# A decoder layer's cross-attention: one masked copy for values and sums, an earlier eviction, and another split of the row maxima

## The chip, the cores and the metric

The kernel runs on one core of a Trainium2 chip. A core has five engines, each with its own queue: TensorE (PE in the profile; its weight loads are PEld), VectorE (DVE), ScalarE (ACT), GpSimd (POOL) and SyncE (SP), which here only issues DMAs. The engines wait for one another through semaphores. The metric is the device time of one execution in microseconds (us). An interval or a change is called measurable for this kernel from about half a per cent on.

## The reference, cut to what matters

A post-norm decoder layer on x of [32, 112, 256] with a context of [32, 375, 128]: gated linear attention, then cross-attention, then a feed-forward network whose weights get an addition from the tokens; each ends in a residual and a layer norm. The change touches the cross-attention alone:

```python
qh = (q @ Wq + bq).reshape(B, LQ, HEADS, D_K).transpose(0, 2, 1, 3)    # 32 x 16 heads x 112 x 16
kh = (k @ Wk + bk).reshape(B, LKV, HEADS, D_K).transpose(0, 2, 1, 3)   # 32 x 16 heads x 375 x 16
vh = (v @ Wv + bv).reshape(B, LKV, HEADS, D_K).transpose(0, 2, 1, 3)
scores = jnp.einsum('bhqd,bhkd->bhqk', qh, kh) * scale
attn = jax.nn.softmax(scores, axis=-1)
out = jnp.einsum('bhqk,bhkd->bhqd', attn, vh)
return concat @ Wo + bo          # and then x = layernorm(x + this)
```

## The kernel before, in words

Three phases follow one another: the gated linear attention (GLA), the cross-attention (function `attention_phase`, which the change edits) and the feed-forward network. In the cross-attention one batch element b is one step (two of them, j = 0 and 1, make a pair p), and each step has 12 slots. The steps b = 4 to 23 come from a hardware loop over pairs; those before and behind are written out. The slots fix, on every engine, the order of the work; each engine goes through its own list and waits on semaphores.

- Scores: in each slot PE makes the transposed scores of four heads against 128 of the 375 keys into one of two PSUM banks (L1022), and ACT takes their exponential into one of six `PT` tiles (L1144). PE may overwrite a bank once the exponential of two slots before is done.
- Row maxima: the exponentials need the maximum of each row first. So PE also makes the scores untransposed, `row_scores` (L1009), for one or two heads at a time, two slots to two steps ahead, and DVE reduces them to their negated maximum `nm` (L1110). The 16 heads are cut into 11 groups g0 to g10 by the list `HEADS` (first head, number of heads); a group of two heads is a "pair" (two PSUM banks, one reduction of 112x750), a group of one a "single" (112x375). g0 to g3 are made in slots 8 to 11, g4 to g10 in slots 0 to 6. Before a group PE waits until the group two before it has been reduced: `after(pe, s["max_done"], a * GROUPS_OF + g - 1)`.
- In slot 7 PE waits for all 11 reductions and transposes `nm` (L1035).
- Weighting: in slots 1, 4, 7 and 10 PE multiplies three exponentials with the values (L987, `weigh`) into `pv_bank`. A row of ones beside the values gives the sums of the softmax. The heads of even units put their values in rows 0 to 15 of a group of 32 partitions and the sum in row 16; those of odd units have the sum in row 15 and the values in rows 16 to 31. The last weighting of step b-1 is in slot 1 of step b.
- Normalising the step before, b-1: ACT copies `pv_bank` to `aT` in slot 2 (L1149). DVE spreads the sums over each group's 32 partitions by two shuffles (`zb`, L1090) in slot 3 and merges those of odd units by a masked copy under `upper` (L1093); in slot 4 a second masked copy does the same for the values (L1095). ACT takes the logarithm of the sums in slot 4 (L1153) and the reciprocal as an exponential in slot 5 (L1157); DVE multiplies in slot 6 (`aN`, L1100), and PE projects with `wo` in slot 7 (L1057). Slots 8 to 11 have the residual and the layer norm.
- Feeding the steps to come: PE projects keys (slots 8 and 10, two steps to four ahead), queries (slot 5) and values (slots 2, 4, 6; `product` at L131 and L956); ACT evicts each piece one slot later (L1179, L1182, L1185); POOL splits keys and queries into three bf16 parts (L1208 to L1232), and SP writes them to DRAM and reads them back in stacked form as `KS` and `QS` (L889, L893). PE waits for that stack before g0, in slot 8 (L1004). The projection of a value piece waits for the eviction of the piece before (`prior`).

Of the kernel before, what the change touches and what calls it, by code (L numbers as in the profile page):

```python
# [44 lines left out]
def constants():  # L45

    f = np.float32
    ident = np.eye(128, dtype=f)
    mask = np.zeros((S, LEVELS, S), np.int32)
    for n in range(LEVELS - 1):  # L50
        for l in LEFT[n]:
            for r in RIGHT[n]:
                for lb in range(l[1]):
                    for rb in range(r[1]):
                        if lb == rb:
                            s0, t0 = l[0] + lb * l[2], r[0] + rb * r[2]
                            mask[s0:s0 + l[3], n, t0:t0 + r[3]] = 1
    s, t = np.arange(S)[:, None], np.arange(S)[None, :]
    mask[:, LEVELS - 1, :] = (s // BASE == t // BASE) & (s <= t)
    assert (mask.sum(1) == (s <= t)).all()  # L60
    masks = np.repeat(mask[:, :, None, :], SEG, axis=2).reshape(S, LEVELS * SEG * S)
    keep = np.ones((128, SEG, S), f)
    keep[:, :, 0] = 0
    vmask = np.ones((128, CHUNKS), f)
    vmask[0:CHUNK[1] + 128 - CHUNK[2], 2] = 0
    row = np.arange(128)
    batch_of = np.where(row % 32 < FB * LR, row % 32 // LR, -1)
    own_batch = (batch_of[:, None] == np.arange(FT)[None, :] // S).astype(f)
    upper = np.repeat((row[:, None] % 32 >= DK).astype(np.int32), 2 * S, axis=1)
    own_rows = np.repeat((row[:, None] % LR == np.arange(LR)[None, :]).astype(f)[:, :, None], E // LR, axis=2)  # L70
    return {"c_upper": upper.reshape(128, 2, S), "c_own_batch": own_batch, "c_own_rows": own_rows, "c_vmask": vmask, "c_ident": ident, "c_masks": np.ascontiguousarray(masks), "c_keep": keep.reshape(128, SEG * S)}


def after(eng, sem, value):
# [722 lines left out]
def attention_phase(nc, m, ctx, io):  # L797
    def sb(name, shape, dt=F32):
        return ctx.enter_context(nc.sbuf_tensor(name, shape, dt))
# [6 lines left out]
    wkp, wvp = ([m.att[f"{n}{i}"] for i in range(2)] for n in ("wkp", "wvp"))  # L806
    ctxp = [[m.att[f"ctxp{j}{i}"] for i in range(2)] for j in range(2)]
    wo = sb("wo", [128, UNITS // 2, E])
    upper = sb("upper", [128, 2, S], I32)
    idb = sb("idb", [128, 128], BF16)  # L810
    KS = [[sb(f"KS{k}{j}", [SHIFT_ROW + 1, NH, SC], BF16) if k or j else m.att["KS00"] for j in range(2)] for k in range(2)]
    QS = [[sb(f"QS{k}{j}", [SHIFT_ROW + 1, NH, S], BF16) if k or j else m.att["QS00"] for j in range(2)] for k in range(2)]
    V = [m.att["V0"], sb("V1", [128, 2, CHUNKS, NH * VW + 1])]
    RING = 6
    HEADS = [(0, 2), (2, 1), (3, 2), (5, 1), (6, 2), (8, 1), (9, 2), (11, 1), (12, 2), (14, 1), (15, 1)]
    GROUPS_OF = len(HEADS)
    MAXIMA = {**{8 + g: (2, (g,)) for g in range(4)}, **{g - 4: (1, (g,)) for g in range(4, GROUPS_OF)}}
    PT = [sb(f"PT{k}", [128, W]) for k in range(RING)]
    nm = sb("nm", [S, NH], BF16)
    ones = sb("ones", [NH, SC], BF16)  # L820
    mT = sb("mT", [NH, S], BF16)
    aT = sb("aT", [128, W])
    zb = [sb(f"zb{i}", [128, 2, S]) for i in range(2)]
    lz = sb("lz", [128, 2, S])
    rz = sb("rz", [128, 2, S])
    aN = sb("aN", [128, 2, S])
    by_unit = aT[:, :].rearrange("p (w r s) -> p w r s", w=2, r=2)
    r2 = sb("r2", [S, E])
    x2 = [sb(f"x2{k}", [S, E]) for k in range(2)]
    st = sb("st_a", [S, 6])  # L830
# [39 lines left out]

    def bank_of(g, i):

        return 2 if g % 2 and g < GROUPS_OF - 1 else i

    with nc.Block() as block:
        @block.sync
        def _(sp):
            sp.dma_start(wo[:, :, :], io["Wo_units"]).then_inc(s["w_here"], 16)
            sp.dma_start(upper[:, :, :], io["c_upper"]).then_inc(s["w_here"], 16)
            sp.wait_ge(s["ones_done"], 2)  # L880
            sp.dma_start(KS[0][0][SHIFT_ROW:SHIFT_ROW + 1, :, :], ones[:, :]).then_inc(s["ones_in"], 16)
            sp.dma_start(KS[0][1][SHIFT_ROW:SHIFT_ROW + 1, :, :], ones[:, :]).then_inc(s["ones_in"], 16)
# [179 lines left out]
        def _(dve):  # L1062
# [10 lines left out]
            def step(p, half, k):  # L1073
                for j in range(2):
                    b = p * 2 + j
                    for slot in range(SLOTS):
                        if slot == 7 and there(b + 4, B):
                            dve.wait_ge(s["ctx_in"], (b + 5) * 16)
                            after(dve, s["v_ps"], (b + 3) * CHUNKS)
                            apart(dve, m)  # L1080
                            high(dve, ctxp[j][0][:, :], ctxr[:, :]).then_inc(s["ctx_high"], 1)
                            dve.wait_ge(s["ctx_high"], b + 5)
                            apart(dve, m)
                            dve.tensor_tensor(ctxp[j][1][:, :], ctxr[:, :], ctxp[j][0][:, :], ALU.subtract).then_inc(s["ctx_low"], 1)
                        if there(b - 1, B) and slot == 3:
                            dve.wait_ge(s["aT_done"], b)
                            after(dve, s["lz_done"], b - 1)
                            apart(dve, m)
                            for r in range(2):
                                dve.stream_shuffle(zb[r][:, :, :], by_unit[:, :, r, :], [DK - r] * 32).then_inc(s["zb_done"], 1)  # L1090
                            dve.wait_ge(s["zb_done"], b * 4 - 2)
                            apart(dve, m)
                            dve.copy_predicated(zb[0][:, :, :], upper[:, :, :], zb[1][:, :, :]).then_inc(s["zb_done"], 1)  # L1093
                        if there(b - 1, B) and slot == 4:
                            dve.copy_predicated(by_unit[:, :, 0, :], upper[:, :, :], by_unit[:, :, 1, :]).then_inc(s["zb_done"], 1)  # L1095
                        if there(b - 1, B) and slot == 6:
                            dve.wait_ge(s["rz_done"], b)
                            after(dve, s["wo_ps"], b - 1)
                            dve.wait_ge(s["zb_done"], b * 4)
                            dve.tensor_tensor(aN[:, :, :], by_unit[:, :, 0, :], rz[:, :, :], ALU.mult).then_inc(s["aN_done"], 1)  # L1100
                        a, _, _, groups = maxima(b, j, slot, k)
                        if there(a, B):

                            for g in groups:
                                first, n = HEADS[g]
                                dve.wait_ge(s["max_ps"], a * GROUPS_OF + g + 1)
                                if g == 0:
                                    after(dve, s["mT_ps"], a)
# [22 lines left out]
        def _(act):  # L1131
            act.preload_act_table_set(LOG_EXP)

            def step(p, half, k):
                nk = 1 - k
                for j in range(2):
                    b = p * 2 + j
                    work = pieces(p, j)
                    for slot in range(SLOTS):
# [3 lines left out]
                            after(act, s["pv_ps"], n + 1 - RING)  # L1143
                            act.activation(PT[(j * SLOTS + slot) % RING][:, :], st_bank[slot % 2][:, 0:W], ACT.Exp).then_inc(s["pt_done"], 1)  # L1144
                        if there(b - 1, B):
                            if slot == 2:
                                act.wait_ge(s["pv_ps"], b * SLOTS)
                                after(act, s["aN_done"], b - 1)
                                act.activation(aT[:, :], pv_bank[:, 0:W], ACT.Copy).then_inc(s["aT_done"], 1)  # L1149
                            if slot == 4:  # L1150

                                act.wait_ge(s["zb_done"], b * 4 - 1)
                                act.activation(lz[:, :, :], zb[0][:, :, :], ACT.Ln).then_inc(s["lz_done"], 1)  # L1153
                            if slot == 5:
# [510 lines left out]
```

## Time and profile before

| | before |
|---|---|
| median of 3 runs | 1069.23 us (1068.42 to 1073.97) |
| the profiled execution, its own time | 1074.1 us |
| its span, first to last instruction | 1072.0 us |
| PE busy | 909.8 us (85%) |
| DVE busy | 830.3 us (77%) |
| ACT busy | 572.6 us (53%) |
| POOL busy | 582.3 us (54%) |

The cross-attention fills some 350 us to 812 us of the span. A busy PE is modelled and not PE at its peak, so stalls of PE are read here from the starts of its rows. In a timeline row the figures are start, duration, engine, line, operation, what it writes and reads, and the number of instructions merged in the row; in brackets the idle time before it and what ended it.

### The profile page before, as it was taken

To read this page: it belongs to the slowest core of one execution; us is meant where nothing else is said; L and a number is where in the kernel's file an instruction comes from. 1 tells how busy PE (TensorE), PEld (TensorE's weight loads), DVE (VectorE), ACT (ScalarE), POOL (GpSimd) and SP (SyncE) were. 2 spreads that over 40 slices of the span, in tenths; PEclk is the share of its full clock that TensorE was granted. 3 is DMA by queue.
4 is the path that set the end of the run, shared out by engine and by line. 5 is a ranking of instruction groups with operands and counts; after the bars stand their busy time and mean duration, and the time that the engine had idled before them with its cause. 6 is when DMAs were issued, how large, how long until landed. Compare 5 with 4: busy or idle time off the path is not lost. (4 is left out here: it accounts for less than half of the span.)

```text
span 1072.0 us, 28061 instructions
## 1 busy us (share of the span) xinstructions
PE 909.8 (85%) x9208; PEld 749.0 (70%) x9208; DVE 830.3 (77%) x1654; ACT 572.6 (53%) x1188; POOL 582.3 (54%) x665
## 2 busy tenths in 40 slices
PE   3588888878855699999999999999983899999996
PEld 2477777778754467777777777777652688888886
DVE  3588888888754868888888888888853978888885
ACT  0565656566422267777777777777762223333332
POOL 4668776776648645555555555556301643433333
PEclk9799999999986799999999999999996899999999
DMA  4101101010014676676767776677701100000001
GB/s 133 35 10 36 34 17 34 17 34 9 17 44 114 176 183 169 171 174 176 182 176 182 177 173 171 177 181 183 171 8 58 45 5 23 21 21 21 21 19 35
DMA packets 84276, 97.39 MB, mean 91 GB/s; under 512 B 33090, under 2 KB 77316, under 8 KB 81028
## 3 DMA queue, kind: packets, MB, share of 16 engines
q1 hardware_dynamic: 84212, 96.58, 35.2%
q8 instruction: 35, 0.57, 0.2%
q14 instruction: 29, 0.24, 0.1%
HBM read 68.52 MB, written 27.87 MB: 90 GB/s over the span
## 5 line engine op out<-in xcount | busy, mean ns | idle before, releaser
L1110 DVE TENSOR_REDUCE nm<-bank 112x1 bf16<-112x375 f32 (+1 forms) x352 | 244.7, 720 | 59.5 <-PE bank L1009 59.2
L1144 ACT ACTIVATE PT<-bank 128x448 f32<-128x448 f32 x384 | 206.0, 548 | 90.5 <-PE bank L1022 89.4
L1009 PE MATMUL bank<-KS,QS 126*112 126x375 bf16 x512 | 148.9, 343 | 21.4 <-DVE nm L1110 14.3
L1022 PE MATMUL bank<-QS,KS 127*128 127x112 bf16 x1536 | 140.6, 214 | 2.6 <-ACT PT L1144 2.6
L1540 POOL TENSOR_TENSOR hT<-h,hT 128x448 fp32r<-128x448 f32 x64 | 79.2, 1272 | 103.7 <-DVE hT L124 103.7
L1022 PEld LDWEIGHTS bank<-QS,KS 127*128 127x128 bf16 x1536 | 98.4, 99 | 37.9 <-ACT PT L1144 12.1
L124 POOL CAST kp<-kf 128x375 bf16<-128x375 f32 x64 | 31.8, 497 | 141.3 <-ACT kf L1179 126.3
L131 PEld LDWEIGHTS bank<-w,hT 128*112 128x112 f32 x768 | 92.0, 175 | 12.1 <-issue 6.0
L987 PE MATMUL bank<-PT,V 128*17 128x112 f32 (+1 forms) x3072 | 100.1, 263 | 0.3 <-ACT aT L1149 0.2
L131 PE MATMUL bank<-w,hT 128*112 128x256 f32 x768 | 96.6, 281 | 3.1 <-POOL hT L1540 2.8
L131 PE MATMUL bank<-xp,w 128*128 128x448 f32 x384 | 92.7, 377 | 2.5 <-DVE w L1466 2.5
L1505 ACT ACTIVATE h<-bank,b 128x448 f32<-128x448 f32 x64 | 40.6, 635 | 99.5 <-PE bank L1375 99.5
L489 PE MATMUL bank<-qh,kh 128*112 128x112 f32 x640 | 76.5, 275 | 14.5 <-DVE aT L637 14.5
L987 PEld LDWEIGHTS bank<-PT,V 128*17 128x17 f32 (+1 forms) x3072 | 68.0, 103 | 26.5 <-issue 11.6
L489 PEld LDWEIGHTS bank<-qh,kh 128*112 128x112 f32 x640 | 71.5, 187 | 16.9 <-DVE aT L637 16.2
L1009 PEld LDWEIGHTS bank<-KS,QS 126*112 126x112 bf16 x512 | 54.7, 131 | 40.2 <-DVE nm L1110 30.4
L131 PEld LDWEIGHTS bank<-xp,w 128*128 128x128 f32 x384 | 74.3, 195 | 10.5 <-DVE w L1466 3.2
L131 PE MATMUL bank<-xp,w_inp 128*128 128x224 f32 x384 | 53.6, 301 | 31.1 <-POOL xp L745 31.1
L773 POOL TENSOR_TENSOR kh<-kk,dec 128x256 f32<-128x256 f32 (+1 forms) x64 | 44.6, 698 | 58.6 <-ACT dec L731 58.6
L131 PEld LDWEIGHTS bank<-xp,w_inp 128*128 128x128 f32 x384 | 50.6, 214 | 36.6 <-POOL xp L745 23.3
L124 DVE CAST hT<-h 128x448 fp32r<-128x448 f32 x64 | 70.3, 1170 | 0.0
L131 PE MATMUL bank<-wvp,ctxp 128*128 128x256 f32 x288 | 60.9, 321 | 5.9 <-DMA upper<-in_c_upper 5.2
(182 smaller groups left out, 2008.1 us busy)
## 6 DMA issues: line engine op xcount, KB each, us to landing
k_parts<-kp SPq DMA_DIRECT2D x32, 562.5 KB, 4.9
KS<-k_parts SPq DMA_DIRECT2D x32, 562.5 KB, 5.2
KS<-k_parts SPq DMA_DIRECT2D x32, 375.0 KB, 6.1
ctxr<-in_ctxT SPq DMA_DIRECT2D x32, 187.5 KB, 2.6
KS<-k_parts SPq DMA_DIRECT2D x32, 187.5 KB, 6.2
q_parts<-qp SPq DMA_DIRECT2D x16, 336.0 KB, 3.5
QS<-q_parts SPq DMA_DIRECT2D x32, 168.0 KB, 5.9
xT<-in_xT SPq DMA_DIRECT2D x16, 224.0 KB, 2.8
```

What stands on the lines that cost most here:

```text
L124: return eng.tensor_copy(out, a)
L131: mm = pe.matmul(out, a[x], b[y], start=start and i == 0, stop=stop and i == 2)
L489: mm = pe.matmul(a_bank[(k * LEVELS + l) % 2][0:S, j * S:(j + 1) * S], kh[k][:, l, j, :], qh[k][:, l, j, :], start=True, stop=True)
L773: pool.tensor_tensor(blocks(kh[k][:, l], run), blocks(kk, run), blocks(dec[:, l], run), ALU.mult)
L987: mm = pe.matmul(pv_bank[32 * i:32 * i + v.shape[1], u * S:(u + 1) * S], v, PT[(j * SLOTS + slot) % RING][:, i * S:(i + 1) * S], start=(c ...
L1009: mm = pe.matmul(mx_bank[bank_of(g, h - first)][0:S, 0:SC], QS[kk][jj][0:SHIFT_ROW, h, :], KS[kk][jj][0:SHIFT_ROW, h, :], start=True, stop ...
L1022: mm = pe.matmul(st_bank[slot % 2][:, i * S:(i + 1) * S], KS[k][j][:, u * 4 + i, CHUNK[c]:CHUNK[c] + 128], QS[k][j][:, u * 4 + i, :], star ...
L1110: dve.tensor_reduce(nm[:, first:first + n], src, AX.X, ALU.max, negate=True).then_inc(s["max_done"], 1)
L1144: act.activation(PT[(j * SLOTS + slot) % RING][:, :], st_bank[slot % 2][:, 0:W], ACT.Exp).then_inc(s["pt_done"], 1)
L1505: act.activation(h[:, t, :], h_bank[t % len(h_bank)][:, 0:FT], ACT.Gelu, bias=b1[:, t:t + 1]).then_inc(s["gelu_done"], 1)
L1540: pool.tensor_tensor(hT[1][:, t, :], h[:, t, :], hT[0][:, t, :], ALU.subtract).then_inc(s["h_low"], 1)
```

## The change

Three edits in `attention_phase`:

1. `HEADS` is cut in another way. It still has 11 groups, five pairs and six singles. g6 (slot 2) becomes a single and g10 (slot 6) a pair; the others keep their size. So pairs are now in slots 8, 10, 0, 4 and 6. `bank_of` loses the exception for the last group.
2. `aT` and `zb` are two halves of one tile `both`; one masked copy of 448 columns, in slot 4, does what two of 224 did in slots 3 and 4. The logarithm waits for it. The mask `upper` is 448 columns wide.
3. ACT evicts `pv_bank` in slot 1 instead of slot 2, into the order even units, odd units.

```diff
-    HEADS = [(0, 2), (2, 1), (3, 2), (5, 1), (6, 2), (8, 1), (9, 2), (11, 1), (12, 2), (14, 1), (15, 1)]
+    HEADS = [(0, 2), (2, 1), (3, 2), (5, 1), (6, 2), (8, 1), (9, 1), (10, 1), (11, 2), (13, 1), (14, 2)]
...
-    aT = sb("aT", [128, W])
-    zb = [sb(f"zb{i}", [128, 2, S]) for i in range(2)]
+    both = sb("both", [128, 2, 2, 2 * S])
+    aT, zb = (both[:, :, i, :] for i in range(2))
...
-        return 2 if g % 2 and g < GROUPS_OF - 1 else i
+        return 2 if g % 2 else i
...
                             for r in range(2):
-                                dve.stream_shuffle(zb[r][:, :, :], by_unit[:, :, r, :], [DK - r] * 32).then_inc(s["zb_done"], 1)
-                            dve.wait_ge(s["zb_done"], b * 4 - 2)
+                                dve.stream_shuffle(zb[:, r, :], aT[:, r, :], [DK - r] * 32).then_inc(s["zb_done"], 1)
+                        if there(b - 1, B) and slot == 4:
+                            dve.wait_ge(s["zb_done"], b * 3 - 1)
                             apart(dve, m)
-                            dve.copy_predicated(zb[0][:, :, :], upper[:, :, :], zb[1][:, :, :]).then_inc(s["zb_done"], 1)
-                        if there(b - 1, B) and slot == 4:
-                            dve.copy_predicated(by_unit[:, :, 0, :], upper[:, :, :], by_unit[:, :, 1, :]).then_inc(s["zb_done"], 1)
+                            dve.copy_predicated(both[:, 0, :, :].rearrange("p k n -> p (k n)"), upper[:, :], both[:, 1, :, :].rearrange("p k n -> p (k n)")).then_inc(s["zb_done"], 1)
...
-                            if slot == 2:
+                            if slot == 1:
                                 act.wait_ge(s["pv_ps"], b * SLOTS)
                                 after(act, s["aN_done"], b - 1)
-                                act.activation(aT[:, :], pv_bank[:, 0:W], ACT.Copy).then_inc(s["aT_done"], 1)
+                                act.activation(aT.rearrange("p r (w s) -> p r w s", w=2), pv_bank[:, 0:W].rearrange("p (w r s) -> p r w s", w=2, r=2), ACT.Copy).then_inc(s["aT_done"], 1)
```

On DVE, in a step that is written out (b = 2), from slot 2's maxima to slot 6's, before. `nm<-bank` is a reduction of row maxima (its second number is the count of heads), `zb` the spread sums, `aT` the evicted values:

```order
L1110 TENSOR_REDUCE nm<-bank 112x2
L1090 STREAM_SHUFFLE zb<-aT 128x224 x2
L1093 COPY_PREDICATED zb<-upper,zb 128x224
L1110 TENSOR_REDUCE nm<-bank 112x1
L1095 COPY_PREDICATED aT<-upper,aT 128x2x112
L1110 TENSOR_REDUCE nm<-bank 112x2
L1110 TENSOR_REDUCE nm<-bank 112x1
L1100 TENSOR_TENSOR aN<-aT,rz 128x224
L1110 TENSOR_REDUCE nm<-bank 112x1
```

The same stretch of DVE now; the first row holds slots 1 and 2, and lines are those of the changed kernel:

```order
L1108 TENSOR_REDUCE nm<-bank 112x1 x2
L1089 STREAM_SHUFFLE both<-both 128x224 x2
L1108 TENSOR_REDUCE nm<-bank 112x1
L1093 COPY_PREDICATED both<-upper,both 128x448
L1108 TENSOR_REDUCE nm<-bank 112x2
L1108 TENSOR_REDUCE nm<-bank 112x1
L1098 TENSOR_TENSOR aN<-both,rz 128x224
L1108 TENSOR_REDUCE nm<-bank 112x2
```

The maximum of slot 2 has one head in place of two, no masked copy stands between the shuffles and the maximum of slot 3, one copy of double width is behind it, and the last maximum has two heads.

On ACT the same step, from the exponentials of slots 0 and 1 on, now (before, `aT<-bank` stood behind the exponential of slot 2, directly ahead of `x1T<-bank`). `PT` is an exponential, `V` and `qf` are evictions of projected values and queries, `lz` and `rz` the logarithm and the reciprocal:

```order
L1142 ACTIVATE PT<-bank 128x448 x2
L1147 ACTIVATE both<-bank 128x2x224
L1142 ACTIVATE PT<-bank 128x448
L1171 ACTIVATE x1T<-bank 128x2x112
L1142 ACTIVATE PT<-bank 128x448
L1183 ACTIVATE V<-bank,vmask 128x16x16
L1142 ACTIVATE PT<-bank 128x448
L1151 ACTIVATE lz<-both 128x224
L1142 ACTIVATE PT<-bank 128x448
L1155 ACTIVATE rz<-lz 128x224
L1183 ACTIVATE V<-bank,vmask 128x16x16
```

The eviction of `pv_bank` moved ahead of the exponential of slot 2; the rest of ACT's order stands.

## Rows read from the trace of the kernel before

**Rows 1.** Windows of one step each: us, busy per engine, clock, DMA.
```profile
556.50:570.49 13.99, 13.47 (x202) 10.18 (x194) 11.81 (x25) 10.26 (x26) 6.28 (x10) 1.00 0.78 192
...
722.83:736.22 13.39, 13.28 (x196) 10.05 (x190) 11.14 (x25) 10.29 (x26) 6.41 (x9) 1.00 0.83 197
```

**Rows 2.** Waits from 400 to 780 us: who, for whom, us, times, longest.
```profile
PE bank L1009 <- DVE nm L1110: 11.3, 27, 0.6
```

**Rows 3.** Timeline of PE, slots 2 to 8 of one step (x: instructions merged).
```profile
581.79 0.36 PE L1022 MATMUL bank<-QS,KS 127*128 127x112 bf16 x4
581.99 0.49 PE L1009 MATMUL bank<-KS,QS 126*112 126x375 bf16 x2
...
583.05 0.36 PE L1022 MATMUL bank<-QS,KS 127*128 127x112 bf16 x4
583.51 0.53 PE L1009 MATMUL bank<-KS,QS 126*112 126x375 bf16 x2
...
585.13 0.37 PE L1022 MATMUL bank<-QS,KS 127*128 127x112 bf16 x4
585.91 0.37 PE L1009 MATMUL bank<-KS,QS 126*112 126x375 bf16 x1 [0.41 <-DVE nm L1110]
...
587.16 0.34 PE L1009 MATMUL bank<-KS,QS 126*112 126x375 bf16 x1
587.33 0.59 PE L131 MATMUL bank<-wvp,ctxp 128*128 128x256 f32 x3
...
588.66 0.21 PE L1035 MATMUL bank<-idb,nm 112*16 112x112 bf16 x1
...
589.96 0.49 PE L1009 MATMUL bank<-KS,QS 126*112 126x375 bf16 x2
```

**Rows 4.** Timeline of DVE, the same slots.
```profile
582.52 0.94 DVE L1110 TENSOR_REDUCE nm<-bank 112x2 bf16<-112x750 f32 x1 [0.42 <-PE bank L1009]
...
583.77 0.41 DVE L1090 STREAM_SHUFFLE zb<-aT 128x224 f32<-128x224 f32 x1
584.33 1.09 DVE L1093 COPY_PREDICATED zb<-upper,zb 128x224 f32<-128x224 int32 x1
585.32 0.54 DVE L1110 TENSOR_REDUCE nm<-bank 112x1 bf16<-112x375 f32 x1
...
586.15 1.38 DVE L1110 TENSOR_REDUCE nm<-bank 112x2 bf16<-112x750 f32 x2
```

**Rows 5.** Timeline of ACT, the same slots.
```profile
582.27 0.55 ACT L1144 ACTIVATE PT<-bank 128x448 f32<-128x448 f32 x1 [0.64 <-PE bank L1022]
582.71 0.54 ACT L1149 ACTIVATE aT<-bank 128x448 f32<-128x448 f32 x1
...
586.45 0.47 ACT L1185 ACTIVATE V<-bank,vmask 128x256 f32<-128x256 f32 x1
```

**Rows 6.** Timeline of POOL, the same slots.
```profile
583.72 0.50 POOL L124 CAST kp<-kr 128x375 bf16<-128x375 f32 x1
584.30 0.85 POOL L1232 TENSOR_TENSOR kp<-kr,kp 128x375 bf16<-128x375 f32 x1
```

**Rows 7.** Timelines of POOL and DVE around masked copies of other steps.
```profile
386.44 0.50 POOL L124 CAST kp<-kr 128x375 bf16<-128x375 f32 x1
...
722.88 1.04 POOL L1232 TENSOR_TENSOR kp<-kr,kp 128x375 bf16<-128x375 f32 x1
...
386.72 0.49 DVE L1093 COPY_PREDICATED zb<-upper,zb 128x224 f32<-128x224 int32 x1
...
722.83 0.42 DVE L1093 COPY_PREDICATED zb<-upper,zb 128x224 f32<-128x224 int32 x1
```

**Rows 8.** The source line of the first masked copy: ns min/median/max.
```profile
L1093 DVE COPY_PREDICATED zb<-upper,zb x32: 414/1016/1095, 386.7 to 808.5; 128x224 f32<-128x224 int32 x32
```

**Rows 9.** Groups by shape: a masked copy of 448 columns, in the GLA (mean ns).
```profile
L637 DVE COPY_PREDICATED aT<-masks,bank 112x448 f32<-112x448 int32 x16 | 10.8, 675 | 15.7 <-PE bank L489 15.7
```

**Rows 10.** DMA issues, window 583.2 to 584 us: the last `QS` load, us to landing.
```profile
QS<-q_parts SPq DMA_DIRECT2D x1, 56.0 KB, 5.6
```

More of the change, by code:

```diff
@@ L68, in constants @@
     own_batch = (batch_of[:, None] == np.arange(FT)[None, :] // S).astype(f)
-    upper = np.repeat((row[:, None] % 32 >= DK).astype(np.int32), 2 * S, axis=1)
+    upper = np.repeat((row[:, None] % 32 >= DK).astype(np.int32), 4 * S, axis=1)
     own_rows = np.repeat((row[:, None] % LR == np.arange(LR)[None, :]).astype(f)[:, :, None], E // LR, axis=2)
-    return {"c_upper": upper.reshape(128, 2, S), "c_own_batch": own_batch, "c_own_rows": own_rows, "c_vmask": vmask, "c_ident": ident, "c_masks": np.ascontiguousarray(masks), "c_keep": keep.reshape(128, SEG * S)}
+    return {"c_upper": upper, "c_own_batch": own_batch, "c_own_rows": own_rows, "c_vmask": vmask, "c_ident": ident, "c_masks": np.ascontiguousarray(masks), "c_keep": keep.reshape(128, SEG * S)}
 def after(eng, sem, value):
@@ L808, in attention_phase @@
     wo = sb("wo", [128, UNITS // 2, E])
-    upper = sb("upper", [128, 2, S], I32)
+    upper = sb("upper", [128, W], I32)
     idb = sb("idb", [128, 128], BF16)
@@ L821, in attention_phase @@
     mT = sb("mT", [NH, S], BF16)
-    aT = sb("aT", [128, W])
-    zb = [sb(f"zb{i}", [128, 2, S]) for i in range(2)]
-    lz = sb("lz", [128, 2, S])
-    rz = sb("rz", [128, 2, S])
+    both = sb("both", [128, 2, 2, 2 * S])
+    aT, zb = (both[:, :, i, :] for i in range(2))
+    lz = sb("lz", [128, 2 * S])
+    rz = sb("rz", [128, 2 * S])
     aN = sb("aN", [128, 2, S])
-    by_unit = aT[:, :].rearrange("p (w r s) -> p w r s", w=2, r=2)
     r2 = sb("r2", [S, E])
@@ L878, in _ @@
             sp.dma_start(wo[:, :, :], io["Wo_units"]).then_inc(s["w_here"], 16)
-            sp.dma_start(upper[:, :, :], io["c_upper"]).then_inc(s["w_here"], 16)
+            sp.dma_start(upper[:, :], io["c_upper"]).then_inc(s["w_here"], 16)
             sp.wait_ge(s["ones_done"], 2)
@@ L1098, in step @@
                             after(dve, s["wo_ps"], b - 1)
-                            dve.wait_ge(s["zb_done"], b * 4)
-                            dve.tensor_tensor(aN[:, :, :], by_unit[:, :, 0, :], rz[:, :, :], ALU.mult).then_inc(s["aN_done"], 1)
+                            dve.wait_ge(s["zb_done"], b * 3)
+                            dve.tensor_tensor(aN[:, :, :].rearrange("p w s -> p (w s)"), aT[:, 0, :], rz[:, :], ALU.mult).then_inc(s["aN_done"], 1)
                         a, _, _, groups = maxima(b, j, slot, k)
@@ L1145, in step @@
                         if there(b - 1, B):
-                            if slot == 2:
+                            if slot == 1:
                                 act.wait_ge(s["pv_ps"], b * SLOTS)
                                 after(act, s["aN_done"], b - 1)
-                                act.activation(aT[:, :], pv_bank[:, 0:W], ACT.Copy).then_inc(s["aT_done"], 1)
+                                act.activation(aT.rearrange("p r (w s) -> p r w s", w=2), pv_bank[:, 0:W].rearrange("p (w r s) -> p r w s", w=2, r=2), ACT.Copy).then_inc(s["aT_done"], 1)
                             if slot == 4:
-                                act.wait_ge(s["zb_done"], b * 4 - 1)
-                                act.activation(lz[:, :, :], zb[0][:, :, :], ACT.Ln).then_inc(s["lz_done"], 1)
+                                act.wait_ge(s["zb_done"], b * 3)
+                                act.activation(lz[:, :], zb[:, 0, :], ACT.Ln).then_inc(s["lz_done"], 1)
                             if slot == 5:
@@ L1156, in step @@
                                 after(act, s["aN_done"], b - 1)
-                                act.activation(rz[:, :, :], lz[:, :, :], ACT.Exp, scale=-1.0).then_inc(s["rz_done"], 1)
+                                act.activation(rz[:, :], lz[:, :], ACT.Exp, scale=-1.0).then_inc(s["rz_done"], 1)
                             if slot == 10:
```

## The prediction

> **What bounds the kernel now.** I read the windows of single steps first, then the waits, then the timelines of one step on PE, DVE, ACT and POOL, and last what masked copies cost elsewhere. In the windows the reader sees a step of the loop take 13.99 us with PE busy 13.47, and a later, written-out one 13.39 with PE busy 13.28 [rows 1]. PE sets the pace in both; what can be won is what PE stands still or is stretched. The table of waits has one candidate: PE waits for a row maximum of DVE before L1009, 27 times, 11.3 us [rows 2].
>
> That is a lower bound, since a merged row hides part of a stall, so I read the starts on PE [rows 3]. From a slot's scores to its first row scores PE needs 0.20 us where nothing holds it (581.79 to 581.99, slot 2). In slot 4 it takes 0.46 (583.05 to 583.51), in slot 5 0.78 (585.13 to 585.91). The stalls are 0.26 and 0.58, together 0.84 us a step. DVE explains both [rows 4]. g8 (slot 4) needs g6 reduced; that pair starts at 582.52, lasts 0.94 and ends at 583.46, just before 583.51. g9 (slot 5) needs g7 reduced; its reduction starts only at 585.32, lasts 0.54 and ends at 585.86, just before 585.91. It is late because the two shuffles, a wait for them (0.56 from the second shuffle to the copy) and the first masked copy (1.09) stand ahead of it.
>
> The copy is slow in the loop only. Its durations are 414/1016/1095 ns [rows 8]; the 21 of the 32 that start between 417 and 696 us have 0.81 to 1.09, the other eleven 0.41 to 0.49. At 584.33 it starts 0.03 behind the start of a POOL operation of 0.85 (584.30) and ends at 585.42, 0.27 behind that one's end [rows 4, 6]. At 722.83 the copy starts 0.05 ahead of POOL's, takes 0.42, and POOL's takes 1.04 [rows 7]. So whichever comes second waits. In steps like the second the period is 0.6 shorter [rows 1], close to the 0.58 stall: the trace has nearly made this part of the experiment by itself.
>
> By the Trainium skill (SBUF — State Buffer, "Who interferes with whom") a DVE instruction with two SBUF inputs contends with a GpSimd instruction that reads SBUF, and the one that starts first holds the shared ports for its whole length. The two starts just described agree.
>
> **The change part by part.** All times are laid on the step of rows 3 to 6.
>
> *g6 as a single.* PE needs one matmul less in slot 2 (0.49 against 0.33 for the row, so 0.16 less) and one more in slot 6: zero over the step. The reduction of g6 can start 0.16 sooner, at 582.36, and lasts 0.54 as the single of 585.32 does, so it ends at 582.90 in place of 583.46. PE comes to g8 at 583.05 − 0.16 + 0.20 = 583.09, and the stall of 0.26 is gone with 0.19 to spare.
>
> *Eviction in slot 1.* The shuffles now want `aT` at 582.90. The old eviction ends at 583.25 (582.71 + 0.54) and would be 0.35 late. ACT is idle for 0.64 before the exponential of slot 2 at 582.27 [rows 5]; an eviction of 0.54 fits into it and ends by 582.2, since PE's weighting of slot 1 is over when that idle time begins (an estimate, from PE being at slot 2 by 581.79). Its operands now come in four pieces of 112 columns. The trace has no such copy: from below it costs nothing more, from above it costs what the eviction of `V` does, 0.47 for 256 columns in pieces of 16 [rows 5], which for 448 would be 0.82, 0.28 more. That would hold the exponential of slot 2, and PE in slot 4 by about 0.2. I take nothing, the form being nearer to the plain copy. If this cover is gone it costs 21 times 0.2, some 4 us.
>
> *No masked copy before g7.* Shuffles at 582.90 and 583.21; g7's reduction starts at about 583.55 and ends at about 584.1. PE comes to g9 not before 585.13 − 0.16 − 0.26 + 0.20 = 584.91. The stall of 0.58 is gone with 0.8 to spare. The wait for the shuffles, 0.56 before, lies beside this reduction.
>
> *The merged copy.* It can start at about 584.0, where POOL's CAST runs from 583.72 to 584.22 [rows 6]. Free, 448 columns cost 0.675 [rows 9]; twice the slowest of 224 gives 2.19 [rows 8]. Between these ends I go by what it meets. At 386.72 a copy began inside the same CAST (386.44 to 386.94) and ended at 387.21, 0.27 behind it [rows 7]: DVE gets in ahead of POOL's next operation. With 224 more columns (0.675 − 0.414 = 0.26) the copy ends 0.53 behind the CAST, at 584.75: a duration of 0.75. What was 1.09 + 0.48 in two copies is half of that, and POOL's next operation starts some 0.45 late, which its own idle time takes up.
>
> *Who waits behind the copy.* Three dependants, each against PE's new time, 0.84 earlier than before from slot 6 on. (a) The pair g8 is reduced from 584.75 to 585.69; g10 in slot 6 needs it at 587.16 − 0.84 − 0.16 = 586.16. (b) On ACT the logarithm, an exponential, the reciprocal and the eviction of `V` follow one another; before, from the copy's end (585.42) to the end of that eviction (586.45 + 0.47 = 586.92) it took 1.50. Now it ends at 586.25, and PE's projection in slot 6 (L131) wants it at 587.33 − 0.84 = 586.49. (c) g10, now a pair, has its scores 0.53 behind 586.16 and its reduction ends at 587.63; the transpose in slot 7 wants it at 588.66 − 0.84 = 587.82. All three hold, with 0.47, 0.24 and 0.19. These are small covers; for what they let through I take 0.1 a step.
>
> *The stacks.* A step shorter by 0.84 meets the DMAs. The last `QS` load of this turn, issued about 583.2, lands 5.6 later, at 588.8 [rows 10], and PE starts g0 at 589.96 [rows 3]: 1.15 to spare. The queue's chain begins with the query's eviction of the step before, so it moves with about one step's gain, and 0.3 stays. Turns differ, so between 0 and 0.84 of each second step may be lost, 0 to 9 us in all. I take 1.
>
> **Sum.** 21 steps × (0.84 − 0.10) = 15.5. Some six written-out steps lose the slot 4 stall only: 6 × 0.26 = 1.6, an estimate that holds them to be like rows 3 there. Less 1 for the stacks: 16 us. Of the profiled execution's 1074.1 this leaves 1058; the median of the runs is 4.9 below it, so the forecast is 1053.
>
> **The rivals.**
>
> *POOL goes first.* POOL's operation of 584.30 gets in ahead of the copy. The copy then ends 0.53 behind 585.15, at 585.68, with a duration of 1.68. (b) ends at 587.18, 0.69 too late, and the step gains 0.84 − 0.69 = 0.15: 21 × 0.15 + 1.6 − 1 = 4 us, so 1065. For it: the two POOL operations are 0.08 apart, and the looped steps settled once before on the bad order. Against: 386.72. The rule of the skill's page named above is for it as much as against it, as it makes everything hang on who issues first.
>
> *The stacks bind.* Every second step loses its gain: 7 to 8 us are left, 1061. For it: 0.3 to spare by my reading, and DMA queues busy 0.78 of a step [rows 1]. Against: earlier POOL work also lets SP start earlier.
>
> *PE was held by something else too.* PE gains only the one stall that the faster steps have shown: the one of slot 5, some 0.5 a step, and nothing in slot 4, since exponentials bind there. 21 × 0.5 is 10 us: 1059.
>
> *Slower.* The merged copy pays POOL's price twice, 2.19 us. It ends at 586.19, eviction (b) ends at 587.69, and PE starts the projection of slot 6 0.36 later than before: 21 × 0.36 = 8 us, so 1077. It decides from a copy of 1.83 on (587.33 − 1.50 − 584.0). For it: the loop's copies were always the slow ones. Against: a copy waits once, for what is running.
>
> **How the numbers follow.** The forecast has 0.60, POOL first 0.12, the stacks 0.10, the other holder 0.11, slower 0.07. Half a per cent, 5 us, is what a measurement of this kernel can tell from no change. POOL first counts as same; the stacks and the other holder as faster. With a little of the forecast's own spread passed to same: faster 0.79, same 0.14, slower 0.07. The predicted time is the forecast's, 1053. Without the 0.1 a step and the 1 us it would be 1050, with a further 0.1 for the covers and some tail gain also 1046; with an eviction of 0.2 more, 1057. The stacks and the other holder lie at 1059 to 1061, POOL first at 1065. The range is 1046 to 1066.
>
> **What would show it.** Right: steps of the loop near 13.2 us; no wait of PE for DVE before L1009 in slots 4 and 5; the merged copy at 0.7 to 0.8, with POOL's operation behind it lengthened or late; the eviction of `aT` between the exponentials of slots 1 and 2 at 0.54. Wrong: a merged copy of 1.3 or more, PE waiting for `V` at L131 in slot 6 or for DVE at L1009 in slot 6, PE waiting at g0 in slot 8 for `QS`, or the exponential of slot 2 behind a longer eviction.

## The result and the profile after

| | before | changed |
|---|---|---|
| median | 1068.99 us (1068.42 to 1073.97, 4 runs) | 1043.88 us (1041.96 to 1048.07, 4 runs) |
| ratio to before | | 0.9756, 95% interval 0.9726 to 0.9786 |
| the profiled execution, its own time | 1074.1 us | 1048.07 us |
| its span | 1072.0 us | 1046.0 us |

The forecast was 1053 us, 16 us faster, with a range of 1046 to 1066. The direction was right and the size was not: the kernel gained 25 us, and the time lies 2 us below the range. The changed kernel was run once more, later and beside other kernels; there it took 1049.77 us (1047.04 to 1051.16), a ratio of 0.9817 (0.9781 to 0.9852), and this median lies inside the range. So the gain is 1.8 to 2.4 per cent, 20 to 25 us; the forecast's 16 is short of both.

The windows of both kernels over the same 20 steps, from the output projection of step b = 3 to that of b = 23. The columns are the window, its length, the busy time and number of instructions of PE, PEld, DVE, ACT and POOL, then clock, DMA share and GB/s. Before:

```profile
421.65:700.08 278.43, 268.26 (x3726) 202.07 (x3721) 237.09 (x481) 204.48 (x500) 157.81 (x220) 1.00 0.70 177
```

And after:

```profile
418.59:677.77 259.18, 258.83 (x3725) 198.50 (x3721) 226.69 (x461) 209.19 (x500) 171.13 (x220) 1.00 0.75 189
```

A step went from 13.92 to 12.96 us on the mean. Most steps are alike to 0.02 us; such an undisturbed step went from 13.91 to 12.92. PE's idle time went from 10.2 us (278.43 − 268.26) to 0.35: in this stretch PE is now the bound by the profile's own count. PE's busy time fell too, by 9.4 us with no work less, because a busy row holds part of a stall.

PE after, slots 2 to 7 of one step; columns as in [rows 3], and lines are one lower (L1021 the scores, L1008 the row scores, L986 the weighting, L1034 the transpose; L131 is the projection of values, as before):

```profile
581.26 0.36 PE L1021 MATMUL bank<-QS,KS 127*128 127x112 bf16 x4
581.46 0.33 PE L1008 MATMUL bank<-KS,QS 126*112 126x375 bf16 x1
...
581.98 0.37 PE L1021 MATMUL bank<-QS,KS 127*128 127x112 bf16 x4
...
582.35 0.36 PE L1021 MATMUL bank<-QS,KS 127*128 127x112 bf16 x4
582.54 0.49 PE L1008 MATMUL bank<-KS,QS 126*112 126x375 bf16 x2
582.96 0.77 PE L986 MATMUL bank<-PT,V 128*17 128x112 f32 x24
...
584.12 0.37 PE L1021 MATMUL bank<-QS,KS 127*128 127x112 bf16 x4
584.33 0.33 PE L1008 MATMUL bank<-KS,QS 126*112 126x375 bf16 x1
...
585.25 0.36 PE L1021 MATMUL bank<-QS,KS 127*128 127x112 bf16 x4
585.45 0.49 PE L1008 MATMUL bank<-KS,QS 126*112 126x375 bf16 x2
585.77 0.62 PE L131 MATMUL bank<-wvp,ctxp 128*128 128x256 f32 x3
586.24 0.37 PE L1021 MATMUL bank<-QS,KS 127*128 127x112 bf16 x4
...
587.14 0.21 PE L1034 MATMUL bank<-idb,nm 112*16 112x112 bf16 x1
```

From a slot's scores to its row scores it is 0.19 in slot 4 and 0.21 in slot 5, where [rows 3] had 0.46 and 0.78. Both stalls are gone. What is left is a short wait in slot 6: `V`'s eviction ends at 585.72 (585.25 + 0.47, below), and the projection behind it starts at 585.77. In the table of waits from 400 to 780 us this is a wait of the weight loads:

```profile
PEld bank L131 <- ACT V L1183: 6.0, 27, 0.7
```

DVE, ACT and POOL after, in the same slots, to be laid beside [rows 4 to 6]:

```profile
581.82 0.55 DVE L1108 TENSOR_REDUCE nm<-bank 112x1 bf16<-112x375 f32 x1 [0.21 <-PE bank L1008]
...
582.60 0.41 DVE L1089 STREAM_SHUFFLE both<-both 128x224 f32<-128x224 f32 x1
582.90 0.54 DVE L1108 TENSOR_REDUCE nm<-bank 112x1 bf16<-112x375 f32 x1
583.36 0.66 DVE L1093 COPY_PREDICATED both<-upper,both 128x448 f32<-128x448 int32 x1
583.90 1.38 DVE L1108 TENSOR_REDUCE nm<-bank 112x2 bf16<-112x750 f32 x2
...
581.23 0.54 ACT L1147 ACTIVATE both<-bank 128x448 f32<-128x448 f32 x1
581.74 0.54 ACT L1142 ACTIVATE PT<-bank 128x448 f32<-128x448 f32 x1
...
585.25 0.47 ACT L1183 ACTIVATE V<-bank,vmask 128x256 f32<-128x256 f32 x1
...
583.19 1.14 POOL L124 CAST kp<-kr 128x375 bf16<-128x375 f32 x1
584.41 0.85 POOL L1230 TENSOR_TENSOR kp<-kr,kp 128x375 bf16<-128x375 f32 x1
```

The eviction takes 0.54 in its new form, between two exponentials. The merged copy takes 0.66, free of any hold, though POOL's CAST starts 0.17 ahead of it; it is the CAST that is stretched, from 0.50 to 1.14.

### The profile page after: what moved, and what is told of

The parts are those of the page before. It is cut to its first block and busy times, and to the rows that moved or that the text cites. A ratio compares the mean times of both kernels' runs of the same rounds, so it can differ in the third digit from the quotient of the medians.

```text
span 1046.0 us, 28029 instructions
## 1 busy us (share of the span) xinstructions
PE 898.1 (86%) x9208; PEld 746.1 (71%) x9208; DVE 818.5 (78%) x1622; ACT 578.9 (55%) x1188; POOL 595.7 (57%) x665
## 5 line engine op out<-in xcount | busy, mean ns | idle before, releaser
L1008 PE MATMUL bank<-KS,QS 126*112 126x375 bf16 x512 | 145.9, 337 | 6.5 <-DVE nm L1108 3.2
L1021 PE MATMUL bank<-QS,KS 127*128 127x112 bf16 x1536 | 140.6, 214 | 2.9 <-ACT PT L1142 2.3
L1021 PEld LDWEIGHTS bank<-QS,KS 127*128 127x128 bf16 x1536 | 96.6, 98 | 38.1 <-ACT PT L1142 10.8
L131 PEld LDWEIGHTS bank<-w,hT 128*112 128x112 f32 x768 | 92.2, 175 | 12.6 <-issue 6.0
L131 PE MATMUL bank<-w,hT 128*112 128x256 f32 x768 | 97.1, 282 | 3.4 <-POOL hT L1538 3.1
L986 PE MATMUL bank<-PT,V 128*17 128x112 f32 (+1 forms) x3072 | 99.6, 262 | 0.1
L131 PE MATMUL bank<-xp,w 128*128 128x448 f32 x384 | 92.1, 376 | 1.0 <-DVE w L1464 1.0
L986 PEld LDWEIGHTS bank<-PT,V 128*17 128x17 f32 (+1 forms) x3072 | 67.6, 103 | 25.9 <-ACT PT L1142 11.8
L773 POOL TENSOR_TENSOR kh<-kk,dec 128x256 f32<-128x256 f32 (+1 forms) x64 | 47.5, 742 | 61.2 <-ACT dec L731 61.2
L131 PE MATMUL bank<-xp,w_inp 128*128 128x224 f32 x384 | 55.2, 307 | 31.3 <-POOL xp L745 31.3
L131 PEld LDWEIGHTS bank<-xp,w 128*128 128x128 f32 x384 | 73.9, 194 | 8.9 <-DVE w L1464 1.7
L131 PEld LDWEIGHTS bank<-xp,w_inp 128*128 128x128 f32 x384 | 52.1, 218 | 35.8 <-issue 18.7
L131 PE MATMUL bank<-wvp,ctxp 128*128 128x256 f32 x288 | 61.9, 325 | 7.0 <-DMA upper<-in_c_upper 5.6
L1008 PEld LDWEIGHTS bank<-KS,QS 126*112 126x112 bf16 x512 | 55.0, 132 | 16.1 <-DVE nm L1108 7.2
```

What stands on the lines that cost most here:

```text
L131: mm = pe.matmul(out, a[x], b[y], start=start and i == 0, stop=stop and i == 2)
L773: pool.tensor_tensor(blocks(kh[k][:, l], run), blocks(kk, run), blocks(dec[:, l], run), ALU.mult)
L986: mm = pe.matmul(pv_bank[32 * i:32 * i + v.shape[1], u * S:(u + 1) * S], v, PT[(j * SLOTS + slot) % RING][:, i * S:(i + 1) * S], start=(c ...
L1008: mm = pe.matmul(mx_bank[bank_of(g, h - first)][0:S, 0:SC], QS[kk][jj][0:SHIFT_ROW, h, :], KS[kk][jj][0:SHIFT_ROW, h, :], start=True, stop ...
L1021: mm = pe.matmul(st_bank[slot % 2][:, i * S:(i + 1) * S], KS[k][j][:, u * 4 + i, CHUNK[c]:CHUNK[c] + 128], QS[k][j][:, u * 4 + i, :], star ...
```

## The experiments

The question was which of the three edits brought what, and why more than forecast. The number I read first in each is the length of an undisturbed step in the loop: the distance between two output projections on PE. It repeats to 0.02 us, where the whole time varies by several us; single steps are up to 1.2 us longer, most of them where PE waits for a stack load. A masked copy is called held where its row is long because it waits for a POOL operation, and free where it does not (0.42 for 224 columns, 0.66 for 448).

| kernel | cut | eviction | masked copies | step, us | ratio to before (95%) |
|---|---|---|---|---|---|
| before | old | slot 2 | slots 3, 4 | 13.91 | |
| e1 | new | slot 2 | slots 3, 4 | 14.02 | 1.0038 (1.0011 to 1.0065) |
| e2 | old | slot 2 | merged | 13.83 | 0.9997 (0.9972 to 1.0023) |
| e3 | old | slot 1 | slots 3, 4 | 13.40 | 0.9890 (0.9844 to 0.9935) |
| e4 | new | slot 1 | slots 3, 4 | 12.92 | 0.9792 (0.9743 to 0.9840) |
| e5 | new | slot 2 | merged | 13.84 | 0.9983 (0.9956 to 1.0010) |
| e6 | old | slot 1 | merged | 13.40 | 0.9885 (0.9854 to 0.9916) |
| changed | new | slot 1 | merged | 12.92 | 0.9756 (0.9726 to 0.9786) and 0.9817 (0.9781 to 0.9852) |

**e1, the new cut alone.** To the kernel before:

```diff
-    HEADS = [(0, 2), (2, 1), (3, 2), (5, 1), (6, 2), (8, 1), (9, 2), (11, 1), (12, 2), (14, 1), (15, 1)]
+    HEADS = [(0, 2), (2, 1), (3, 2), (5, 1), (6, 2), (8, 1), (9, 1), (10, 1), (11, 2), (13, 1), (14, 2)]
...
-        return 2 if g % 2 and g < GROUPS_OF - 1 else i
+        return 2 if g % 2 else i
```

> Before with the new cut of the heads alone (g6 single, g10 pair); two masked copies and the eviction in slot 2 as before. Theory A (DVE's list sets the stalls): the stall of slot 4 goes (0.26), the shuffles wait for the eviction until 583.25 on the clock of the step shown, the first copy starts near 584.1, ahead of POOL's operation of 584.30, takes 0.42, and g7 is reduced by 585.0, about when PE asks. Step about 13.2, time 1050 to 1054. Theory B (the masked copies' meeting with POOL is the whole matter and must be taken away by merging): step 13.6 to 13.7, time about 1062.

Measured 1074.44 us against 1071.03, step 14.02: neither theory, it is a little slower. Its timeline says why (ACT, DVE, POOL, PE; `LOAD_MASK_SELECT` is the first part of a shuffle):

```profile
564.00 0.54 ACT L1149 ACTIVATE aT<-bank 128x448 f32<-128x448 f32 x1
...
564.78 0.01 DVE L1090 LOAD_MASK_SELECT zb<-aT  x1 [0.59 <-ACT aT L1149]
...
565.68 1.02 DVE L1093 COPY_PREDICATED zb<-upper,zb 128x224 f32<-128x224 int32 x1
...
565.58 0.85 POOL L1232 TENSOR_TENSOR kp<-kr,kp 128x375 bf16<-128x375 f32 x1
...
567.20 0.37 PE L1009 MATMUL bank<-KS,QS 126*112 126x375 bf16 x1 [0.73 <-DVE nm L1110]
```

The shuffles do not follow the eviction's end (564.54) but come 0.24 later, 0.78 behind its start. I had put that at nothing. The copy therefore starts 0.10 behind POOL's operation (0.03 to 0.05 in every second step) and not ahead of it, and is held; g7 is late, and the stall of slot 5, in front of 567.20, eats all that slots 2 and 4 gave.

**e2, the merged copy alone.** The changed kernel with the old `HEADS` and `bank_of` and, as in e5, `slot == 2` for the eviction.

> The changed kernel with the old cut of the heads and the eviction in slot 2: only the merged copy is left of the change. Theory A: the stall of slot 4 stays (0.26), that of slot 5 goes. If a copy that starts within POOL's operation is held until its end, the merged copy starts near 584.6, ends near 585.7 and holds the eviction of V in slot 6: step about 13.6, time 1061. If the merged copy is not held, as in the changed kernel (0.66), step 13.3, time 1053.

Measured 1069.67 us against 1071.03, step 13.83: the copy is held, as in the first branch, but the branch's size (13.6, 1061 us) is missed; there is no gain that the whole time shows. The copy's durations and who waits (DVE's source line, then the table of waits from 400 to 770 us):

```profile
L1093 DVE COPY_PREDICATED both<-upper,both x32: 651/972/1149, 384.0 to 803.0; 128x448 f32<-128x448 int32 x32
...
PEld bank L131 <- ACT V L1183: 13.7, 27, 0.7
...
PE bank L131 <- ACT V L1183: 7.2, 22, 0.5
```

The copy is held, ACT's chain behind it is late, and PE waits for `V` before L131. This is the wait that the prediction named under the rival "POOL goes first".

**e3, the earlier eviction alone.**

```diff
-                            if slot == 2:
+                            if slot == 1:
                                 act.wait_ge(s["pv_ps"], b * SLOTS)
```

> Before with the eviction in slot 1 alone. Theory A: nothing, since the shuffles follow the pair g6, which ends at 583.46, behind the old eviction (583.25): 1069, step 13.9. Theory B (ACT's order in slots 2 and 3 feeds back on PE's scores): up to 0.2 a step less, 1065.

Measured 1059.75 us against 1071.03, step 13.40. Both theories missed: one digit brings 0.51 us a step, half of the whole, and all of it in slots 5 and 6. POOL and DVE of one step:

```profile
563.58 1.04 POOL L1232 TENSOR_TENSOR kp<-kr,kp 128x375 bf16<-128x375 f32 x1
...
563.52 0.42 DVE L1093 COPY_PREDICATED zb<-upper,zb 128x224 f32<-128x224 int32 x1
```

In the loop before, the copy started 0.03 to 0.11 behind POOL's operation, now 0.04 to 0.07 ahead of it (in all loop steps but one). Before, the shuffles already waited for `aT` a little: from the start of g6's reduction to the first shuffle it was 0.91 to 0.98 us, here it is 0.87. About a tenth of a microsecond decides who gets in, and who gets in decides 0.6 us of DVE.

**e4, cut and eviction without the merging.** The diffs of e1 and e3 together.

> Before with the new cut of the heads and the eviction in slot 1, but two masked copies in their old places (slots 3 and 4). Theory A: shuffles at 582.9, first copy about 583.8, g7 reduced by 584.7 and PE asks at 584.9, so no stall in slot 5: step 12.9 to 13.0, time 1044 to 1047, the same as the changed kernel; the merging itself is worth nothing. Theory B: the merging is needed to keep clear of POOL: step 13.4, time 1056.

Measured 1048.97 us against 1071.03, step 12.92: theory A by the step; the time is 2 us above its 1044 to 1047. DVE and POOL:

```profile
555.78 0.42 DVE L1093 COPY_PREDICATED zb<-upper,zb 128x224 f32<-128x224 int32 x1
...
556.55 0.41 DVE L1095 COPY_PREDICATED aT<-upper,aT 128x224 f32<-128x224 int32 x1
...
555.82 0.71 POOL L124 CAST kp<-kr 128x375 bf16<-128x375 f32 x1
556.61 1.03 POOL L1232 TENSOR_TENSOR kp<-kr,kp 128x375 bf16<-128x375 f32 x1
```

Both copies are free; POOL's CAST starts 0.04 behind the first and its operation 0.06 behind the second, and these two are the stretched ones. The merging is not needed.

**e5 and e6, the changed kernel with one edit undone.** e5 has `slot == 2` for the eviction, e6 the old `HEADS` and `bank_of`.

> The changed kernel with the eviction back in slot 2: new cut of the heads and merged copy stay. Theory A (what counts is whether DVE's masked copy starts before or behind POOL's last operation on the keys): the shuffles wait for the eviction, as with the new cut alone (DVE idle 0.59), g7 is still reduced in time, but the merged copy starts about 0.3 behind POOL's operation, lasts 1.0 or more, and the eviction of V behind it holds PE at L131 in slot 6. Step 13.6 to 13.9, time 1060 to 1068. Theory B (the merging and the new cut do it, the eviction is an extra): step 12.9 to 13.1, time 1044 to 1048.

e5: 1066.38 us against 1068.95, step 13.84: theory A. The merged copy is held and PE waits for `V` in slot 6.

> The changed kernel with the old cut of the heads: eviction in slot 1 and merged copy stay. Theory A: g6 is a pair again, the merged copy comes 0.45 later than in the changed kernel, 0.15 behind the start of POOL's last operation, is held (about 1.2) and delays V in slot 6: step 13.6 to 13.8, time 1060 to 1066, worse than the early eviction alone (13.40). Theory B (early eviction lifts the hold whatever the rest): step 13.40, time 1057.

e6: 1057.39 us against 1068.95, step 13.40: theory B's number, and theory A missed. Yet POOL's operation does start first there, as I had expected (DVE, then POOL):

```profile
571.55 0.65 DVE L1093 COPY_PREDICATED both<-upper,both 128x448 f32<-128x448 int32 x1
...
571.40 1.47 POOL L1230 TENSOR_TENSOR kp<-kr,kp 128x375 bf16<-128x375 f32 x1
```

POOL starts 0.15 ahead and is the one that waits, 1.47 in place of 0.85. In e5 the same pair stands otherwise:

```profile
579.79 1.14 DVE L1093 COPY_PREDICATED both<-upper,both 128x448 f32<-128x448 int32 x1
...
579.57 0.85 POOL L1230 TENSOR_TENSOR kp<-kr,kp 128x375 bf16<-128x375 f32 x1
```

POOL is 0.22 ahead and the copy is held. Over the merged copies of all runs up to here, none is held where POOL's operation starts 0.06 to 0.18 ahead, and each is where it starts 0.22 to 0.41 ahead. But the narrow copies of before and e1 are held by one that starts 0.03 ahead. Either width matters, or what stands in front: the narrow ones come out of a wait for the shuffles, the merged ones stand right behind a reduction.

**e9, the merged copy of e6 split in two at its own place.**

```diff
-                            dve.copy_predicated(both[:, 0, :, :].rearrange("p k n -> p (k n)"), upper[:, :], both[:, 1, :, :].rearrange("p k n -> p (k n)")).then_inc(s["zb_done"], 1)
+                            dve.copy_predicated(zb[:, 0, :], upper[:, 0:2 * S], zb[:, 1, :])
+                            dve.copy_predicated(aT[:, 0, :], upper[:, 0:2 * S], aT[:, 1, :]).then_inc(s["zb_done"], 1)
```

> The kernel of e6 (old cut, eviction in slot 1) with its merged copy of 448 columns split into two of 224, both in slot 4, sums first; the first stands where the merged one stood, right behind the reduction of g7, 0.15 behind the start of POOL's last operation on the keys. Theory Q (a masked copy that follows another DVE instruction without a wait takes the port before its recorded start; one that comes out of a wait takes it at its start): the first copy is not held, 0.42, and POOL's operation is stretched; step 13.4, 1057. Theory W (the width of the merged copy made the difference): the first copy is held for some 0.7 and lasts 1.0; the eviction of V comes late, step 13.6 or more, 1063.

Measured 1061.80 us against 1069.89, ratio 0.9920 (0.9895 to 0.9945), step 13.40; DVE and POOL:

```profile
564.81 0.40 DVE L1093 COPY_PREDICATED both<-upper,both 128x224 f32<-128x224 int32 x1
565.11 0.41 DVE L1094 COPY_PREDICATED both<-upper,both 128x224 f32<-128x224 int32 x1
...
564.67 1.53 POOL L1231 TENSOR_TENSOR kp<-kr,kp 128x375 bf16<-128x375 f32 x1
```

A narrow copy, POOL 0.14 ahead, and not held: this and the step are theory Q's, and the width is not the reason. Q's time, 1057, is missed by 5 us; the profiled execution has one step of 14.60, with a wait of 1.01 for a stack load, and a long step b = 2 (below), and the rest is open. That a copy queued behind another DVE instruction asks for the port before its recorded start fits all runs (by more than 0.18 and less than 0.22 us), but is inferred; the records show starts, not requests.

**e7, POOL's operation taken away.** To the kernel before, in POOL's last pass over the keys (the rest of that part of the keys is left out):

```diff
-                            pool.tensor_tensor(kp[:, 2, t, :], kr[:, t, :], kp[:, 1, t, :], ALU.subtract).then_inc(s["k3"], 1)
+                            w = SC if t == 0 else 8
+                            pool.tensor_tensor(kp[:, 2, t, 0:w], kr[:, t, 0:w], kp[:, 1, t, 0:w], ALU.subtract).then_inc(s["k3"], 1)
```

> Before, with the order and all waits as they are, but POOL's last operation on the keys (third part, second half) only 8 columns wide in place of 375: that part of the keys is left out of the computation. Theory A: the first masked copy finds POOL's port free and lasts 0.42 at its old start; nothing else changes; step 13.4, as with the early eviction alone, time 1057 to 1060. Theory B (the copy is slow for a reason of its own, not POOL's): step 13.9, time 1069.

Measured 1059.46 us against 1068.95, ratio 0.9909 (0.9874 to 0.9944), step 13.40: theory A. DVE and POOL:

```profile
572.43 0.44 DVE L1093 COPY_PREDICATED zb<-upper,zb 128x224 f32<-128x224 int32 x1
...
572.40 0.21 POOL L1233 TENSOR_TENSOR kp<-kr,kp 128x8 bf16<-128x8 f32 x1
```

With cut, eviction and DVE's order as before, and the copy at 0.41 to 0.44 at its old place, 0.03 to 0.10 behind POOL's start, the step is the one of e3. So what e3 gained is the hold and nothing else.

**e8, the single in another place.** e4 with g8 (slot 4) as the single even group in place of g6 (slot 2); the end of the list, against e4:

```diff
-(8, 1), (9, 1), (10, 1), (11, 2), (13, 1), (14, 2)]
+(8, 1), (9, 2), (11, 1), (12, 1), (13, 1), (14, 2)]
```

> Eviction in slot 1, two masked copies in their old places, and the single among the even groups at g8 (slot 4) in place of g6 (slot 2); g10 is a pair. Theory A (the single counts where it is on DVE ahead of the shuffles): the stall of slot 4 stays, 0.26 with what follows it, all else is as in the kernel with the new cut and the early eviction (12.92): step 13.2 to 13.3, time 1052 to 1055. Theory B (any single where DVE merges will do): step 12.9, time 1044 to 1048.

Measured 1056.02 us against 1068.95, ratio 0.9860 (0.9827 to 0.9892), step 13.24: theory A by the step, 1 us above its time. The stall of slot 4 is back, and the step is 0.32 longer than e4's (13.24 − 12.92), not 0.26. The single counts in slot 2, where DVE's reduction of it is what slot 4 waits for.

**e10 and e11, the changed kernel with a split copy, and the changed kernel again.** e10 is the diff of e9 on the changed kernel.

> The changed kernel with its merged copy split into two of 224, both in slot 4: the cost of two instructions in place of one at the changed kernel's own place. If the covers behind the copy hold, as in the changed kernel, one more instruction (some 0.06 to 0.1) is hidden: step 12.92, 1043 to 1048. If merging is what keeps the covers whole, g8 or V comes late: step 13.0 or more, 1048 to 1052.

> The changed kernel once more, beside the split one on the same chip, so that the two can be told apart: step 12.92, ratio to before 0.975 to 0.980.

Measured 1047.95 us, ratio 0.9818 (0.9780 to 0.9856), step 12.97, and 1049.77 us, ratio 0.9817 (0.9781 to 0.9852), step 12.92; the second ratio is just outside its expectation. One instruction more costs 0.05 us a step, between the two branches, and nothing that the whole time shows. The 0.05 lies in slot 7 (2.05 in place of 2.00), where the transposition now starts 0.06 behind the last reduction, so the cover (c) of the prediction is most likely used up there. e4, e10 and the changed kernel cannot be told apart by time, and nothing tried here beats them.

## Why the prediction was right or wrong

**Right: what bounds and what goes.** PE waited in slots 4 and 5 for g6 and g7, for the reasons given; both stalls are gone, and PE is busy for nearly all of the step. The covers (a) and (c) held in the changed kernel. The eviction of `V` was forecast to end at 586.25 on the old step's clock; the new step runs 0.53 ahead of it (581.26 for 581.79), and it ends at 585.25 + 0.47 = 585.72, the same point. But PE was to ask for it only 0.24 later (b), and in fact it waits for it, in 27 steps of the table of waits: slots 4 and 5 shrank by more than forecast, so PE is there sooner.

**Wrong: the size of the stalls, the 0.84 a step.** This is the term that failed. It was read as the gap between two starts, and the gap is not the whole cost. PE before, in the step of [rows 3], further rows:

```profile
582.68 0.37 PE L1022 MATMUL bank<-QS,KS 127*128 127x112 bf16 x4
...
583.97 0.77 PE L987 MATMUL bank<-PT,V 128*17 128x112 f32 x24
...
586.97 0.36 PE L1022 MATMUL bank<-QS,KS 127*128 127x112 bf16 x4
...
587.76 0.37 PE L1022 MATMUL bank<-QS,KS 127*128 127x112 bf16 x4
```

By the rows, slot 4 up to its weighting fell from 583.97 − 583.05 = 0.92 to 0.61, 0.31 less in place of 0.26. Slot 5, from its scores to those of slot 6, fell from 1.84 (585.13 to 586.97) to 1.13. The row scores behind a wait take 0.53 or 0.37 in place of 0.49 or 0.33, and the work after them comes later still. Slot by slot, from one slot's scores to the next one's, with the other half of the pair of steps behind the "or":

| slots | forecast | measured |
|---|---|---|
| 2 and 3 | −0.16 | −0.17 |
| 4 | −0.26 | −0.31 |
| 5 | −0.58 | −0.71 or −0.61 |
| 6 | +0.16 | +0.20 or +0.10 |
| the step | −0.84 | −0.99 |

Slots 5 and 6 together fell by 0.51 in both halves, in place of 0.42. The trace before had this number: its undisturbed steps are 13.91 long in the loop and 13.39 behind it, where the copy is free, so 0.52 apart. The 0.6 of the prediction came from a window between two copies, and these are 13.84 and 13.99 apart in turn.

**Of about the right size: the deductions.** The 0.1 a step for thin covers was needed. Slot 6 now takes 0.99 (585.25 to 586.24), where the same work, a pair and a projection of `V`, took 0.89 in slot 2 before (581.79 to 582.68). Before, slot 6 with a single took 0.79 or 0.88, where the same work takes 0.72 in slot 2 now (581.26 to 581.98). So the old step lost 0.31 + 0.71 + 0.07 = 1.09 and the new one loses 0.10, and the forecast had 0.84 and 0.10. The 1 us for the stacks was met too. In the profiled execution PE waited for a `QS` load twice, at 446.09 and at 705.24, and these two steps took 13.46, 1.1 us more together. The first is nearly all of PE's idle time in the window of 20 steps (0.34 of 0.35):

```profile
446.09 0.53 PE L1008 MATMUL bank<-KS,QS 126*112 126x375 bf16 x2 [0.34 <-DMA QS<-q_parts]
```

**Wrong: the ends.** Sorted by output projections, the profiled executions differ by 26.3 us from step b = 1 to b = 32: 3.7 up to b = 3, 19.3 in the 20 steps to b = 23, 1.9 in the next five, 1.4 in the last four. Four of the five written-out steps gained 0.48 each (13.39 to 12.91) and not 0.26: 0.16 in slot 2 and 0.31 in slot 4, and the second head in slot 6, priced at 0.16, cost nothing, as slots 5 and 6 together take 2.12 both times. The fifth had the wait for `QS`. Of the 3.7 at the start, 2.8 are one step, b = 2, which took 17.03 us before and 14.26 after. PE before, and the window behind the wait (clock is the third number from the end):

```profile
394.11 0.53 PE L1009 MATMUL bank<-KS,QS 126*112 126x375 bf16 x2 [2.03 <-DMA QS<-q_parts]
...
394.70:398.10 3.40, 3.40 (x38) 2.16 (x36) 3.20 (x6) 1.83 (x5) 1.00 (x2) 0.50 0.42 121
```

PE stood 2.03 us for a stack load, and then the granted clock was 0.50, the lower of its two levels (1.2 GHz), for 3.4 us. After, the wait was 1.14 and the clock 1.00 (2.4 GHz) for the whole step. The same drop stands in e2, e5 and e9, where this step took 16.7 to 17.2; in the nine others it took 13.5 to 15.4, at 1.00. The wait varies from none (e7) to 2.22 us (e2), and no run shows which edit sets it, so the change cannot claim these 2.8 us. If the other executions have them as the profiled ones do, which no run shows, the time without them would be some 1046.7, just inside the range.

**Wrong: the parts of the change.** The prediction held the eviction to be an enabler for the shuffles and put the gain of slot 5 down to the copy's new place. In fact the eviction alone brings half, all in slots 5 and 6 (e3), and the new cut a small loss without it (e1); with it the cut brings the other 0.48, in slots 2 and 4. The prediction had seen the meeting with POOL, with starts 0.03 to 0.05 apart, and did not ask which edit moves the copy by as much. Its rule for who waits was too simple as well: it let the merged copy wait for the running CAST until 584.22 on its clock, for a duration of 0.75. The copy came 0.17 behind the CAST's start, not 0.28, and was not held, 0.66; with e6 and e9 the likely reason is that it stood right behind a reduction. In the one loop step where the CAST lay 0.30 ahead, the copy took 0.71, close to the forecast:

```profile
454.10 0.71 DVE L1093 COPY_PREDICATED both<-upper,both 128x448 f32<-128x448 int32 x1
...
453.80 0.50 POOL L124 CAST kp<-kr 128x375 bf16<-128x375 f32 x1
```

Of "POOL goes first" the mechanism exists: e2 and e5 are that rival, reached by the eviction staying late.

The Trainium skill (SBUF — State Buffer, "Who interferes with whom") lets the one that issues first hold the shared ports for its whole length. The traces bear out the full hold in both directions; the recorded start, though, does not tell who issued first: POOL's record was 0.06 to 0.18 us ahead in the cases where POOL waited behind a queued copy.

## What to carry to other kernels

Where VectorE and GpSimd work on SBUF at once, look up the distance between the starts of the operations that meet; where it is under a tenth of a microsecond, any edit that moves one of them can switch a wait on or off (here 0.5 us a step), so ask of each edit which side it puts it on, and undo them one by one, for their effects do not add (here +0.11, −0.08 and −0.51 alone, −0.99 together). A stall of TensorE costs more than the gap in front of the waiting row: compare the distance to the next piece of work, stalled and not. And a step that repeats to 0.02 us in the trace tells kernels apart which the whole time does not.

## What the runs showed of the hardware that was not expected

- A masked copy of VectorE right behind another VectorE instruction is not held by a GpSimd operation whose record starts 0.06 to 0.18 us before it, and is held by one that starts 0.22 us before it (e5, e6). Out of a wait it is held by one 0.03 us before it (before, e1).
- Two masked copies in a row kept GpSimd's operation waiting for both: 1.53 us in place of 0.85 (e9).
- From the start of an eviction of 128x448 on ScalarE (0.54) to VectorE's first shuffle that waited for it, 0.78 us passed: 0.24 behind the recorded end (e1).
- TensorE stood 2.03 us waiting for a load, and soon after it had gone on its granted clock was 0.50 for 3.4 us; a step of 14.3 us became one of 17.0 by the longer wait and the clock together (before against the changed kernel, step b = 2).
